# Query products behind the scores of their step, their banks emptied in the next step

**Profile.** One profiled execution on the slowest core, in us unless ns is written; L12 is line 12 of the kernel. 1 busy time (PEld: TensorE's weight loads), 2 busy tenths in 40 slices (PEclk: granted clock), 3 DMA queues, 4 the chain that ended last, 5 costly groups with the idle time before them and its releaser, 6 DMA issues.

```text
span 1632.5 us, 23061 instructions
## 1 busy us (share of the span) xinstructions
PE 1613.0 (99%) x8884; PEld 1387.8 (85%) x8884; DVE 1250.0 (77%) x1680; ACT 898.5 (55%) x1001; POOL 695.2 (43%) x332
## 2 busy tenths in 40 slices
PE   8999999999999999999999999999999999999997
PEld 6889999899999989998889887788888888888876
DVE  6777787787877878788798978867676776867873
ACT  4336454655556555556655565455556555555554
POOL 5004344444444434344444534334444443444466
PEclk9999999999999999999999999999999999999999
DMA  9445445554536455465434565343434334343344
GB/s 260 137 153 152 136 115 139 162 143 122 176 111 169 136 162 148 131 187 155 150 124 158 179 205 165 99 136 111 131 107 132 120 117 128 105 138 114 123 142 155
DMA packets 186028, 233.90 MB, mean 143 GB/s; under 512 B 75328, under 2 KB 145856, under 8 KB 185920
## 3 DMA queue, kind: packets, MB, share of 16 engines
q1 hardware_dynamic: 185920, 232.43, 47.0%
HBM read 182.03 MB, written 33.59 MB: 132 GB/s over the span
## 4 chain that ended last, share of the span: by engine, by line
PE 92%; DVE 6%; issue 1%; ACT 1%; DMA 0%; SPq 0%; POOLq 0%; POOL 0%; ACTq 0%; DVEq 0%
PE ps_s L811 47%; PE ps_acc L983 21%; PE ps_acc L959 7%; PE ps_acc L961 7%; PE ps_acc L960 7%; PE ps_s L836 1%; DVE slots L1366 1%; DVE run L1382 1%; DVE slots L1418 1%; PE ps_s L942 0%; DMA xslab<-in_x_dram 0%; PE ps_s L948 0%; DVE keys_lo L1311 0%; DVE ebuf L1445 0%; DVE accs L1504 0%
## 5 line engine op out<-in xcount | busy, mean ns | idle before, releaser
L736 POOL TENSOR_TENSOR probs_lo<-slots,probs_hi 128x1024 fp32r<-128x1024 f32 x256 | 644.8, 2521 | 908.3 <-ACT probs_hi L1117 908.1
L811 PE MATMUL ps_s<-q_split,keys_hi 128*128 128x512 f32 x2048 | 645.2, 396 | 5.1 <-DVE accs L1504 1.4
L1195 ACT ACTIVATE slots<-slots 128x1024 f32<-128x1024 f32 x256 | 271.3, 1060 | 562.9 <-DVE slots L1418 562.8
L1366 DVE TENSOR_TENSOR slots<-ps_s,mask 128x512 f32<-128x512 f32 x512 | 345.8, 687 | 203.4 <-PE ps_s L811 200.3
L811 PEld LDWEIGHTS ps_s<-q_split,keys_hi 128*128 128x128 f32 x2048 | 371.9, 188 | 86.4 <-DVE q_split L1311 7.3
L811 PE MATMUL ps_s<-q_split,keys_lo 128*128 128x512 f32 x1024 | 403.7, 394 | 0.0
L983 PE MATMUL ps_acc<-probs_hi,vring 128*128 128x512 f32 x1024 | 321.7, 395 | 0.5 <-issue 0.5
L1418 DVE TENSOR_TENSOR slots<-slots,ps_s 128x1024 f32<-128x1024 f32 x256 | 308.9, 1210 | 8.2 <-PE ps_s L948 8.1
L1382 DVE TENSOR_TENSOR run<-run,slots 128x1024 f32<-128x1024 f32 x220 | 309.0, 1404 | 0.9
L959 PE MATMUL ps_acc<-vring,probs_hi 128*128 128x258 f32 x1024 | 291.2, 284 | 0.0
L961 PE MATMUL ps_acc<-vring,probs_lo 128*128 128x258 f32 x1024 | 290.0, 283 | 0.0
(11 more groups left out here) (156 smaller groups left out, 883.8 us busy)
## 6 DMA issues: line engine op xcount, KB each, us to landing
vring<-v_kept SPq DMA_DIRECT2D x128, 514.0 KB, 3.5
vring<-rows_kept SPq DMA_DIRECT2D x112, 512.0 KB, 3.3
adj<-in_adj_dram SPq DMA_DIRECT2D x64, 256.0 KB, 3.8
v_kept<-vring SPq DMA_DIRECT2D x16, 514.0 KB, 3.6
rows_max<-in_L_gnn_masked_x_dram SPq DMA_DIRECT2D x16, 512.0 KB, 4.6
rows_kept<-vring SPq DMA_DIRECT2D x16, 512.0 KB, 4.0
xslab<-in_x_dram SPq DMA_DIRECT2D x8, 512.0 KB, 9.1
e_kept<-ebuf SPq DMA_DIRECT2D x8, 512.0 KB, 3.7
```

Source lines behind the costliest of these rows:

```text
L736: nc.gpsimd.tensor_tensor(probs_lo[:, SLOT[g]], pair_slot(g), f32(probs_hi[:, g % RING]), ALU.subtract).then_inc(p_lo, 1)
L811: last = nc.tensor.matmul(dst, lhs(i, h), rhs(j, h), start=n == 0, stop=n == len(terms) - 1)
L1195: nc.scalar.activation(pair_slot(g), pair_slot(g), ACT.Exp).then_inc(exped, 1)
L1366: nc.vector.tensor_tensor(slots[:, SLOT[g], par * QB:(par + 1) * QB], bank(n), mask[:, place % 2, par], ALU.add).then_inc(bank_done, 1)
```

**Starting point.**

| what | value |
|---|---|
| median of 3 runs | 1633.9 us (1633.13 to 1636.44) |
| profiled execution, its own time | 1634.27 us |
| its span in the trace | 1632.5 us |
| granted TensorE clock | 0.999 |
| PE busy | 1613.0 us, 99% |
| DVE busy | 1250.0 us, 77% |
| ACT busy | 898.5 us, 55% |
| POOL busy | 695.2 us, 43% |
| chain that ended last | PE 92%, DVE 6% |
| L1366, DVE mask of one score half | x512, 687 ns each |
| L811, PE scores, idle ahead of it | 5.1 us in all |

**Computes.**

```python
# layer 0
lQ, lK, lV = masked_x @ Wlq, x @ Wlk, x @ Wlv + blv
s = where(adj, lQ @ lK.T / 16, -1e9)          # 4096 x 4096
m = max(max(s, 1), global_score, es)
res = (exp(s - m) @ lV + ...) / denom          # plus a global and an own edge term
x = layernorm(x + maximum(res, masked_x))
# layer 1
s = where(adj.T, (x @ Wq.T) @ (x @ Wk.T).T, -1e30)
x = layernorm(x + softmax(s, 1) @ (x @ Wv.T))
```

**Modification.** In the step of a block, TensorE computes the block's query products behind the scores instead of ahead of them, and the numbering of the banks follows. ScalarE's copies and VectorE's subtractions of these banks move from late in that step to the next step: on ScalarE behind the mask of the step and ahead of the exponentials, on VectorE behind the masks and the first shift and ahead of the running maximum. For the blocks of layer 1 ScalarE no longer waits for both halves before the first copy. Nothing else differs.

```diff
@@ Banks: the numbering
-            if queries_at(step):
-                self.halves("queries", queries_at(step))
             if values_at(step) is not None:
                 self.add("values", 0, values_at(step))
             if scored_at(step) is not None:
                 self.halves("scores", scored_at(step))
+            if queries_at(step):
+                self.halves("queries", queries_at(step))
@@ TensorE, step(t)
-                if queries_at(t):
-                    query_products(queries_at(t))
                 if joined_at(t) is not None:
                     max_transposes(joined_at(t))
                 if values_at(t) is not None:
                     value_products(values_at(t))
                 if scored_at(t) is not None:
                     scores(scored_at(t))
+                if queries_at(t):
+                    query_products(queries_at(t))
@@ ScalarE
             def queries_high(b):
-                if b:
+                if 0 < b < BLOCKS:
                     act.wait_ge(bank_mm, banks.number("queries", b, 1) + 1)
@@ ScalarE, step(t)
                     if rows_at(t):
                         rows_high(rows_at(t))
+                if queries_at(t - 1):
+                    queries_high(queries_at(t - 1))
                 for p in shifted_at(t):
                     if p == g:
                         exp_pair(p)
...
-                if queries_at(t):
-                    queries_high(queries_at(t))
@@ VectorE, step(t)
                 if keys_at(t):
                     keys_low(*keys_at(t))
+                if queries_at(t - 1):
+                    queries_low(queries_at(t - 1))
                 if rows_at(t):
                     rows_low(rows_at(t))
...
-                if queries_at(t):
-                    queries_low(queries_at(t))
```

**Estimate beforehand.** The prediction took TensorE to bound the kernel, so only gaps between its products counted: 1633.9 - 15 x 0.30 (4.5) = 1629.4 us. It predicted 1629.5 us, range 1627.5 to 1632.5.

**After the run.** New time over old: 0.9979, so close to no change.

| | before | after |
|---|---|---|
| median | 1634.14 us (16 runs, 1632.59 to 1636.44) | 1630.61 us (16 runs, 1629.24 to 1634.03) |
| ratio | | 0.9979, 95% interval 0.9972 to 0.9986 |
| profiled execution, span | 1632.5 us | 1627.7 us |
| first layer-0 value product to last output product | 1500.6 us | 1497.5 us |

What follows compares the result with a forecast made beforehand.

Steps and rivals of the forecast that it cites:

- What bounds the kernel: Whole kernel: TensorE busy 1613.0 of 1632.5 us, product after product in query steps, so only gaps between its products count.
- The main cause: Query steps: second score half waits for the first query bank, rounded by ScalarE and subtracted by VectorE; 0.30 us lost.
- The size of the gain: Query steps of the 15 blocks in the loop: one step taken as typical, 15 x 0.30 = 4.5 us saved.
- I see no new gap: Query steps after the change: score-half mask, about 0.7 us, fits behind four products of 0.69 us; query banks empty in time.
- strongest way to slower: VectorE masks late, second query half waits about 0.7 us in each of 15 blocks: 10.3 us, giving 1639.7; slower 0.04.
- the sum of the forecast: Whole kernel time: 1633.9 us less the 4.5 us of closed gaps gives 1629.4 us.

**Why the prediction was right in its way and off by 1.1 us.**

**What bounds the kernel: right.** The forecast was that TensorE runs without a pause here and only gaps between its products count. The time fell by 3.5 us (1634.14 to 1630.61, ratio 0.9979, interval 0.9972 to 0.9986), and the traces account for 3.1 us of it in TensorE's gaps alone: 4.5 us of gaps gone in the query steps, 2.0 us of new wait in one of them, and 0.6 us less ahead of one set of transposes. That is what the traces show between the first value product and the last output product (1500.6 to 1497.5 us); the other 0.4 us is within the interval.

**The main cause: right.** The forecast was that a block lost 0.30 us because the second score half had to wait for the first query bank, which came back late from ScalarE and VectorE. It was shown from two sides. With the products left ahead of the scores and only ScalarE's wait for both query halves taken away in layer 1, seven gaps closed and the kernel took 1631.88 us against 1633.7; the one gap of that layer that stayed, block 10's, is one where ScalarE was still at the exponentials when both halves were done. With the products behind the scores, but the banks emptied late in the next step instead of first thing, thirteen of fourteen gaps stayed closed, at 1631.13 us. So the late return of that bank was the cause of the gaps; TensorE's new order gives it the time, and where exactly ScalarE and VectorE empty the banks in the next step matters in block 10 alone (1.0 us).

**The size of the gain: right, by two errors that cancel.** 15 x 0.30 = 4.5 us was forecast, from one block taken as typical of all 15. The gap of one block is not removed: in block 1, in the lead steps, it goes from 0.33 to 0.26 us only, since no long value product follows the queries there, as the forecast assumed, but a product of 1.4 us that needs a bank itself. And block 10's gap was 0.65 us and not 0.30. Over the other fourteen blocks the gaps came to 4.5 us, the forecast figure by luck.

**"I see no new gap": this step failed.** The second query half needs the bank of the first score half, so it waits for VectorE's mask. That was the forecast's strongest way to slower, 0.7 us in each of 15 blocks. It did not come in fourteen blocks, where the mask ends 1.4 to 1.8 us ahead, and came in block 9, at 2.0 us. There VectorE had a residual add ahead of the mask that took 3.46 us instead of 1.22, as it began 0.32 us after a subtraction on GpSimd. With block 9 alone put back ahead of its scores, the wait was gone and the kernel took 1628.81 us, near the 1629.4 that the sum of the forecast gave. What the forecast left out was that taking the query subtraction out of that step lets VectorE reach its next add earlier, at a bad moment: before, it had idled 1.6 us for the query copies in that step, and the add stood behind their subtractions at 855.35 us, after GpSimd's subtraction had ended at 854.83 (timelines of VectorE and GpSimd before):

```profile
854.14 1.29 DVE L1311 TENSOR_TENSOR q_split<-ps_s,q_split 128x512 fp32r<-128x512 f32 x2 [1.60 <-ACT q_split L1117]
855.35 1.22 DVE L1517 TENSOR_TENSOR accs<-accs,ebuf 128x1024 f32<-128x1024 f32 x1
```
```profile
852.15 2.68 POOL L736 TENSOR_TENSOR probs_lo<-slots,probs_hi 128x1024 fp32r<-128x1024 f32 x1 [5.29 <-ACT probs_hi L1117]
```

Moving this add alone one step later took block 9's wait away, so the mask's lateness was the add's; but the add met GpSimd there too, another wait of 1.3 us came, and the kernel took 1630.34 us.

**A second effect was not seen:** a wait of 0.6 us ahead of the transposes of one running maximum went away, because VectorE was earlier there. Its size is read from the traces, and no run isolates it; with ScalarE's wait for both halves taken away and the order left as it was, 0.28 us of it stayed.

The measured 1630.6 us lies 1.1 us over the predicted 1629.5, and inside the range.

**What to carry to other kernels.**

Where small products share a rotation of PSUM banks with the main product, place a product whose bank takes two engines to empty so that the longest work that needs no bank follows it: here a value product of 2.8 us behind the queries hides what scores behind them did not, and in block 1, where only 1.4 us of products follow, the wait stayed. Look first for a wait that asks for more than it needs: taking away one wait closed seven of the fourteen gaps without any reordering. And after a reorder, look at every place where an engine lost an idle stretch, since what it does next now meets other engines at another time. What such a meeting costs can often be read beforehand: the trace of the kernel before has it 27 times in VectorE's running maxima.

**What was not expected of the hardware.**

An add on VectorE with both operands in SBUF (128x1024, 1.22 us alone) that begins while GpSimd's subtraction runs ends 1.1 us after that one's end: GpSimd from 848.26 to 850.95 and the add to 852.04 in the changed kernel; GpSimd from 855.07 to 858.17 and the add to 859.25 with the add one step later. Both look as if the add waited for the whole instruction and then took nearly its full time. It was there to be read in the trace of before: 27 running maxima, which also read two operands of 128x1024 from SBUF, began with 0.5 us or more of such a subtraction still to run, and each ended 1.08 or 1.09 us after it, at 1.61 to 3.26 us instead of 1.22. One of them (timelines of VectorE and GpSimd before):

```profile
888.04 3.26 DVE L1382 TENSOR_TENSOR run<-run,slots 128x1024 f32<-128x1024 f32 x1
```
```profile
887.78 2.44 POOL L736 TENSOR_TENSOR probs_lo<-slots,probs_hi 128x1024 fp32r<-128x1024 f32 x1 [1.88 <-ACT probs_hi L1117]
```

This agrees with the Trainium skill, SBUF — State Buffer, section "Who interferes with whom": "A DVE instruction with two SBUF inputs contends with a GpSimd instruction that reads SBUF". The same page's "Summary: rules for kernel authors" says of this pair that the second one to issue "fully blocks" until the first finishes, as the ends above show. The masks, which read one operand from PSUM, keep their time: 295 of the 512 run wholly inside such a subtraction after the change, and none takes over 0.69 us.

Of the 4.5 us of gaps before, the idle time ahead of the matmuls has almost nothing (the view of TensorE's waits has 0.4 us by the subtraction into q_split, in one wait). A product's record is 0.39 us long while the next one regularly starts after 0.23 us, so most of a late start lies under that record: in block 7 the late product started at 681.60, 0.03 us after the record of the one ahead ended. The idle time of the weight loads (7.6 us in 17 waits) gives such places away, and the spacing of the starts gives their size.
